# One transformer layer on eight cores: the attention's side matmuls dealt out anew over the steps of a unit

### What does this kernel compute?

```python
def _layernorm(x, eps=1e-5):                       # over the last axis
    return (x - mean(x)) / sqrt(var(x) + eps)
def attn(x):              # x [8, 2048, 1024]; 8 heads of 256, kv latent of 64
    q = (x @ Wq.T).reshape(b, t, 8, 256)
    kv = x @ Wkv_down.T
    k, v = (kv @ Wk_up.T), (kv @ Wv_up.T)          # per head
    a = softmax(einsum('bqhd,bkhd->bhqk', q, k) / 16)
    return einsum('bhqk,bkhd->bqhd', a, v) @ Wo.T
def ffn(x):               # hidden 3072, integer weights / 127
    return (silu(x @ Wg.T) * (x @ Wu.T)) @ Wd.T
x = x + attn(_layernorm(x))
x = x + ffn(_layernorm(x))
```

### What does the change do?

Values go by 2, 3 and 3 steps in h = 5 to 10 instead of 4 and then 2. Queries and projections stand beside each other in pairs in every unit after the first of the stage, with a side load of one to three pairs in the steps that have one; a unit's first half of both is begun in the unit before. In the stage's first unit (u = 4) the queries stand alone, as before. LN2's sums, which stood in pairs (mean beside mean of squares) in the last steps of p = 3 and in p = 0, now stand alone, four matmuls of one row half in each of h = 9 to 12, the mean in p = 1 and the mean of squares in p = 2; those of the third block come after the second feed-forward unit, with all 128 rows. ScalarE's two small operations for the reciprocal deviation move from p = 0, h = 10, to p = 3, h = 2. MEAN gets a buffer of its own. VectorE's order follows; `second_mean` is split in two.

```diff
-    MEAN = RDEN
+    MEAN = hid_f[:, 6144:6656]
...
-                if h in (0, 1, 2) and u > 0:
-                    values(s - 4 + h % 2, s - 2 + h % 2, 1 - h % 2)
-                if h in (5, 6):
-                    values(u * NKC, u * NKC + 4, 1 - h % 2)
-                if h > 6:
-                    values(s - 4 + h % 2, s - 2 + h % 2, 1 - h % 2)
+                turn = 1 - h % 2
+                if u > 0 and h < 3 or h > 10:
+                    values(s - 4 + h % 2, s - 2 + h % 2, turn)
+                elif h in (5, 6):
+                    values(u * NKC, u * NKC + 2, turn)
+                elif h in (7, 8):
+                    values(u * NKC + 2, u * NKC + 5, turn)
+                elif h in (9, 10):
+                    values(u * NKC + 5, u * NKC + 8, turn)
...
-            def query_rows(u, c, turn):
-                rows = ROWS[turn]
+            def rows_of(M, turn):
+                return ROWS[turn if M is M0 else 1 - turn]
+            def query_rows(u, c, turn, M=M0):
+                rows = rows_of(M, turn)
...
-            def mean_rows(tb, c, turn):
-                rows = ROWS[1 - turn]
+            def mean_rows(tb, c, M, turn):
+                rows = rows_of(M, turn)
                 e.wait_ge(g_xb, tb * NCH + c + 1)
-                m = e.matmul(M1, avg[rows, :], xh_at(c, tb)[rows, :],
+                m = e.matmul(M, avg[rows, :], xh_at(c, tb)[rows, :],
...
+            def queries_beside(u, cs, turn, tb, o, ps):
+                follow()
+                for i in range(max(len(cs), len(ps))):
+                    if turn == 1 and i < len(ps):
+                        m = project_rows(tb, o, ps[i], turn)
+                    if i < len(cs):
+                        m = query_rows(u, cs[i], turn)
+                    if turn == 0 and i < len(ps):
+                        m = project_rows(tb, o, ps[i], turn)
+                return m
...
             for u in range(NPAIR, NU):
                 tb, p = u // NPAIR - 1, u % NPAIR
                 w = tb * NCH
+                first = 13 if p in (1, 2) else 11
                 for h in range(NKC):
                     turn = 1 - h % 2
                     attend(u, h)
+                    if h == 0 and NPAIR < u < NU - 1:
+                        queries_beside(u + 1, (2, 3), turn, tb - (p == 0), 2 * ((u - 1) % NPAIR),
+                                       (2, 3)).then_inc(p_turn, 1)
+                        turns += 1
+                    if h == 0 and u == NU - 1:
+                        follow()
+                        for q in (2, 3):
+                            project_rows(tb, 4, q, turn)
+                            project_rows(tb, 5, q, turn, M0)
+                    if u == NPAIR and 3 <= h <= 8:
+                        if h == 3:
                             e.wait_ge(v_msb, NPAIR)
+                            e.wait_ge(v_qp, u + 1)
+                        follow()
+                        for c in ((0, 1, 2), (3, 4, 5), (6, 7))[(h - 3) // 2]:
+                            m = query_rows(u + 1, c, turn, M1)
+                        if h < 8:
                             m.then_inc(p_turn, 1)
                             turns += 1
+                    if NPAIR < u < NU - 1 and 3 <= h <= 6:
+                        o = (NCH - 1, 1, 3, 5)[p]
+                        if h == 3:
+                            e.wait_ge(v_wo, w + (0, 1, 3, 5)[p] if p else w - 1)
+                        m = queries_beside(u + 1, (4, 5, 6) if h < 5 else (7,), turn, tb - (p == 0), o,
+                                           (0, 1, 2) if h < 5 else (3,))
+                        if h < 6:
                             m.then_inc(p_turn, 1)
                             turns += 1
+                    if u == NU - 1 and 3 <= h <= 6:
+                        if h == 3:
+                            e.wait_ge(v_wo, w + 6)
                         follow()
+                        for q in ((0, 1, 2) if h < 5 else (3,)):
+                            if turn == 0:
+                                project_rows(tb, 7, q, turn, M0)
+                                m = project_rows(tb, 6, q, turn)
+                            else:
+                                project_rows(tb, 6, q, turn)
+                                m = project_rows(tb, 7, q, turn, M0)
+                        if h < 6:
                             m.then_inc(p_turn, 1)
                             turns += 1
+                    if tb > 0 and p in (1, 2) and 9 <= h <= 12:
+                        if h == 9:
+                            e.wait_ge(v_wo, w + 2 * p)
                         follow()
+                        for c in range(4 * ((h - 9) // 2), 4 * ((h - 9) // 2) + 4):
+                            m = (mean_rows if p == 1 else mean_sq_rows)(tb - 1, c, M1, turn)
+                        if h < 12:
+                            m.then_inc(p_turn, 1)
+                            turns += 1
+                    if h == first and u < NU - 1:
+                        e.wait_ge(v_qp, u + 2)
+                        e.wait_ge(v_wo, w + 2 * p)
+                        if p == 1:
+                            e.wait_ge(v_mean, tb)
+                        if p == 2:
+                            e.wait_ge(v_var, NTB + tb)
+                    if h >= first and u < NU - 1:
+                        qs = ((2, 3) if h == 15 else (0, 1) if p in (1, 2) else ((h - 11) // 2,))
+                        if u + 2 < NU:
+                            m = queries_beside(u + 2, qs, turn, tb, 2 * p, qs)
+                        else:
+                            follow()
+                            for q in qs:
+                                if turn == 0:
+                                    project_rows(tb, 5, q, turn, M0)
+                                    m = project_rows(tb, 4, q, turn)
+                                else:
+                                    project_rows(tb, 4, q, turn)
+                                    m = project_rows(tb, 5, q, turn, M0)
                         m.then_inc(p_turn, 1)
                         turns += 1
...
-            tb = NTB - 2
             values(NSTEP - 4, NSTEP - 2, 1)
-            follow()
-            for c in (2, 3):
-                mean_rows(tb, c, 1)
-                m = mean_sq_rows(tb, c, 1)
-            m.then_inc(p_turn, 1)
-            turns += 1
             values(NSTEP - 2, NSTEP, 0)
-            follow()
-            for c in range(4, NCH):
-                mean_sq_rows(tb, c, 0)
-                m = mean_rows(tb, c, 0)
-            m.then_inc(p_turn, 1)
-            turns += 1
             values(NSTEP - 2, NSTEP, 1)
-            follow()
-            for c in range(4, NCH):
-                mean_rows(tb, c, 1)
-                mean_sq_rows(tb, c, 1)
-            for n in range(4):
-                gate_up(n)
+            gate_up(0)
+            gate_up(1)
+            e.wait_ge(v_wo, (NTB - 1) * NCH)
+            e.wait_ge(g_xb, (NTB - 1) * NCH)
+            mean(2 * NTB - 2, M1)
+            e.wait_ge(g_sq, (NTB - 1) * NCH)
+            mean_sq(2 * NTB - 2, M0, SQ2)
+            gate_up(2)
+            gate_up(3)
...
-                if u >= 2 * NPAIR and u % NPAIR == 0 and kc == 10:
+                if u >= 2 * NPAIR and u % NPAIR == 3 and kc == 2:
...
-                if p in (1, 2):
-                    residual(tb, 3 * p - 3, M1)
+                if u > NPAIR:
+                    residual(tb - (p == 0), 2 * ((u - 1) % NPAIR), M1)
+                if u == NU - 1:
+                    residual(tb, 5, M0)
                 sums(u - 1)
-                if p == 0 and tb > 0:
-                    second_mean(tb - 1, M1)
-                    second_var(tb - 1, M0)
                 weight_sums(u - 1)
-                if p > 0:
-                    residual(tb, (0, 1, 4, 6)[p], M1)
+                if u == NU - 1:
+                    residual(tb, 6, M1)
+                    residual(tb, 7, M0)
+                else:
+                    queries(u + 1, M1 if u == NPAIR else M0)
+                    if u > NPAIR:
+                        residual(tb - (p == 0), (NCH - 1, 1, 3, 5)[p], M1)
                 one_over(u - 1, 0)
                 one_over(u - 1, 1)
                 attended(u - 1)
-                if u + 1 < NU:
-                    queries(u + 1, M0)
-                if p > 0:
-                    residual(tb, (1, 2, 5, 7)[p], M1)
                 if p == 1 and tb > 0:
+                    second_mean(tb - 1, M1)
+                    second_mean_square(tb - 1)
+                if p == 2 and tb > 0:
+                    second_var(tb - 1, M1)
+                if p == 2 and tb > 0:
                     second_centre(tb - 1)
-                if p == 2 and tb > 0:
+                if p == 3 and tb > 0:
                     second_norm(tb - 1)
```

More of the change, by code:

```diff
@@ L401, in follow @@
                     e.wait_ge(p_turn, turns)
-            def query_rows(u, c, turn):
-                rows = ROWS[turn]
+            def rows_of(M, turn):
```

(107 more changed lines are left out.)

### What does the profiler show before the change?

One profiled execution on the slowest core, in us unless ns is written; L12 is line 12 of the kernel. 1 busy time (PEld: TensorE's weight loads), 2 busy tenths in 40 slices (PEclk: granted clock), 3 DMA queues, 4 the chain that ended last, 5 costly groups with the idle time before them and its releaser, 6 DMA issues.

```text
span 840.6 us, 14059 instructions; the slowest of 8 cores (838.0 to 840.6 us)
## 1 busy us (share of the span) xinstructions
PE 813.9 (97%) x4688; PEld 380.5 (45%) x4742; DVE 318.0 (38%) x405; ACT 332.5 (40%) x387; POOL 100.7 (12%) x153
## 2 busy tenths in 40 slices
PE   7799999999999999999999999999999999999998
PEld 3333335445545545444444444444444444444444
DVE  2645565545764665752222112222111222112222
ACT  2467889998998996231111110000111111110000
POOL 8000001310420332032010100000301010000000
PEclk9999999999999999999999999999999999999999
DMA  8999940000000003078222311000843131001223
GB/s 120 165 209 186 266 130 12 2 2 2 1 2 2 2 1 51 1 99 132 46 43 34 49 28 25 1 1 1 124 78 51 25 51 26 1 1 51 102 106 142
DMA packets 18880, 49.79 MB, mean 59 GB/s; under 512 B 1792, under 2 KB 2432, under 8 KB 17792
## 3 DMA queue, kind: packets, MB, share of 16 engines
q0 software_dynamic: 13824, 32.12, 24.6%
q1 hardware_dynamic: 4992, 16.78, 5.5%
HBM read 72.61 MB, written 8.39 MB: 96 GB/s over the span
## 4 chain that ended last, share of the span: by engine, by line
PE 93%; DMA 3%; issue 2%; ACT 1%; POOL 1%; DVE 0%; ACTq 0%; DVEq 0%; POOLq 0%
PE pm L718 19%; PE pu L379 14%; PE ps L641 13%; PE ps L646 13%; PE ps L355 8%; PE pu L646 7%; PE pu L641 7%; PE pm L418 4%; DMA xr<-wq 3%; PE pm L407 2%; ACT att L747 1%; PE pm L303 1%; PE pm L428 1%; PE pm L342 1%; PE pm L448 1%
## 5 line engine op out<-in xcount | busy, mean ns | idle before, releaser
L747 ACT ACTIVATE att<-ps 128x1024 bf16<-128x1024 f32 x256 | 250.3, 1028 | 40.5 <-PE ps L355 36.6
L718 PE MATMUL pm<-hid,att 128*128 128x512 bf16 x742 | 162.8, 379 | 0.7
L379 PE MATMUL pu<-att,kvt 64*128 64x512 bf16 x1024 | 156.5, 376 | 0.0
L778 ACT ACTIVATE kva<-ps 128x512 bf16<-128x512 f32 x64 | 38.0, 596 | 246.0 <-PE ps L641 246.0
L355 PE MATMUL ps<-att,kva 64*128 64x512 bf16 x512 | 108.8, 378 | 10.3 <-ACT att L747 3.2
L718 PEld LDWEIGHTS pm<-hid,att 128*128 128x128 bf16 x756 | 74.0, 98 | 89.2
L993 DVE SCALAR_TENSOR_TENSOR hid<-ps,kva 128x512 bf16<-128x512 f32 x64 | 44.1, 691 | 158.8 <-PE ps L646 158.8
L1033 DVE TENSOR_TENSOR xr<-pm,xr 128x512 f32<-128x512 f32 x63 | 43.6, 692 | 119.6 <-PE pm L718 119.6
L379 PEld LDWEIGHTS pu<-att,kvt 64*128 64x128 bf16 x1024 | 59.1, 93 | 44.7 <-issue 26.2
L355 PEld LDWEIGHTS ps<-att,kva 64*128 64x128 bf16 x512 | 31.6, 93 | 66.7 <-issue 52.1
L646 PE MATMUL ps<-xh,wat 128*128 128x512 bf16 x248 | 59.9, 379 | 0.4
(11 more groups left out here) (119 smaller groups left out, 694.2 us busy)
## 6 DMA issues: line engine op xcount, KB each, us to landing
xr<-x SPq DMA_DIRECT2D x4, 2048.0 KB, 14.3
out<-xr SPq DMA_DIRECT2D x7, 1024.0 KB, 4.5
att<-wd POOLq DMA_DIRECT2D x24, 256.0 KB, 12.2
xh<-x POOLq DMA_DIRECT2D x4, 1024.0 KB, 22.3
xr<-wq POOLq DMA_DIRECT2D x8, 512.0 KB, 40.3
hid<-wo POOLq DMA_DIRECT2D x8, 512.0 KB, 68.6
wgu<-wg POOLq DMA_DIRECT2D x12, 256.0 KB, 3.9
wgu<-wu POOLq DMA_DIRECT2D x12, 256.0 KB, 4.6
```

The source lines that it names most:

```text
L379: m = e.matmul((UA, UB)[hd], kvt[ROWS[r], kc * 192 + hd * 64:kc * 192 + hd * 64 + 128], PT[s % NP][ROWS[r], hd * 512:(hd + 1) * 512], star ...
L718: m = e.matmul((M0, M1)[i % 2], WD[:, c * 1024 + o * 128:c * 1024 + (o + 1) * 128], hid_at(c, tb), start=(c == 0), stop=(c == NHALF - 1))
L747: e.activation(PT[s % NP], PS[s % 2], AF.Exp, scale=SC_ATTN).then_inc(a_exp, 1)
L778: e.activation(SILU[n % 4], GU[n % 3][0], AF.Silu, scale=INV127).then_inc(a_silu, 1)
```

### What were the times without the change?

| | before |
|---|---|
| time, median of 3 | 841.65 us (841.5 to 842.22) |
| profiled execution: its own time, span | 842.16 us, 840.6 us |
| granted TensorE clock, eight cores | 0.996 to 1.0 |
| PE busy in the span | 813.9 us (97%) |
| ACT busy, DVE busy | 332.5 us (40%), 318.0 us (38%) |
| exponentials of the steps (L747) | 256, 1028 ns each, 40.5 us idle before them |

### What was expected?

In units 4 to 15 TensorE and the exponential limit by turns, with up to four pairs fitting under the exponential. Terms in us: 2.8 + 4 - 1.3 - 1.4, about 4 less; predicted 837.4 us, range 832.5 to 842.

### Did it help?

New time over old: 0.9955, so close to no change.

| | before | after |
|---|---|---|
| time, median of 4 runs each | 841.93 us | 838.43 us (836.61 to 839.1) |
| ratio, 95% interval | | 0.9955, 0.9938 to 0.9972 |
| span of the profiled execution, median of each die's cores | 839.2, 838.9 us | 834.8, 834.6 us |
| units 1 to 3 (median of the cores) | 54.59 us | 56.01 us |
| units 4 to 7 | 67.28 us | 62.61 us |

A forecast was written before the change was run, and what follows sets the result against it.

The forecast's parts named there:

- Units with p = 0 and 3, steps of four pairs: In units 4 to 15, most steps drop to four pairs; two such units take about 31.4 us, 5 us less.
- Units with p = 1 and 2 that carry LN2's sums: Four steps with the sums take about 6.2 us instead of 4.2; both units together about 37, 3.5 us more.
- The first block, which has no sums to carry: First block of units 4 to 15: without sums to carry, it gains about 4 us.
- The third block's sums behind the attention: At the end, 16 full matmuls stand where ten pairs stood: 1.3 us more.
- ScalarE's reciprocal deviation: Its operations move into steps that the exponential bounds: about 0.7 us more, twice.
- later blocks: Two later blocks gain about 1.4 us each, before about 0.7 us more, twice, for ScalarE's moved operations.
- The way to slower that was named: Unpaired sums and VectorE's wait at h = 13 cost 2 us in four units, even steps 1.0: about 845 us.

### Why was the prediction right, and where its steps were off?

A *unit* is a pair of heads on 512 queries, in 16 steps (h = 0 to 15); a step is a pair of score matmuls, an exponential, some value matmuls and the side matmuls dealt out by this change. p is the unit's place in its block of four. A half-row matmul takes 64 of TensorE's 128 rows, and two on different halves run beside each other as a pair. LN2's sums are the mean and the mean of squares for the second layer norm.

The main cause: the even distribution of the values, beside side matmuls that are dealt out over the same steps. TensorE and ScalarE pace the steps by turns, since only two score buffers stand between them, and steps over the exponential's 0.92 us are made good by the light ones behind them only in part. With values and side matmuls dealt out evenly a step of four pairs takes 0.86 us in h = 5 and 6. With the old four-and-two distribution of values put back in units 4 to 15, with the same matmuls in each unit, those two steps took 1.29 and 1.30 us, 0.75 over two exponentials, and the two light steps behind them 0.65 and 1.07, only 0.12 under; units 4 to 15 took 204.1 us instead of 198.6, and the kernel 842.28 us instead of 838.43, no faster than before the change. Evenness of the values is worth 5.5 us there; the change as a whole made those units 7.3 us shorter. What the even values would give with the side matmuls in their old places was not run.

The prediction was 4 us less, 837.4; measured were 838.43 against 841.93, 3.5 us less, and 4.3 in the cores' spans. Point by point:

- Units with p = 0 and 3, steps of four pairs: 31.4 us for two of them was predicted, from 36.6. They took 15.43 and 15.41, together 30.8. Right in size; the terms that the prediction named (twelve steps at 0.92, two at 1.08, 0.4 of waits) make only 13.6 us a unit, and the other two steps, 2.1 us, were not named. The even steps in h = 5 and 6 took 0.86 and not 0.92. The count also supposed that the two of a pair stand beside each other in the program; they need not: with a step's queries all ahead of its projections, or behind them, all twelve units together took only 2.3 us more.
- Units with p = 1 and 2 that carry LN2's sums: 3.5 us more for both was predicted; 3.1 in the second block and 2.9 in the third were measured. Four steps with lone sums took 5.65 us where 6.2 was predicted, and the same steps without sums 3.65 where 4.2 was. The difference, 2.0 us, was right; the price behind it wasn't. A lone half-row matmul does not cost a whole slot of 0.21 us: by an estimate, fourteen pairs at 0.213 are 2.99 us, and the other 2.66 us make 0.17 for each of the sixteen sums; the trace shows the next step's first score, on the free rows, starting ahead of the last sum. Whole matmuls in their place did not make these four steps shorter, 5.71 us with eight of them, because each change between half rows and whole ones costs some 0.10 us; but with h = 13 behind them five steps took 7.31 us instead of 7.59, and with the eight in three steps, so that a light one stood ahead of h = 13, 6.90, the kernel 834.64 us instead of 838.43.
- The first block, which has no sums to carry: 4 us less predicted, 4.7 measured (67.28 to 62.61).
- The third block's sums behind the attention: 1.3 us more predicted; from the last score matmul to the end 1.4 more were measured, 515.99 to 517.41.
- ScalarE's reciprocal deviation: 0.7 us a time was predicted. The second block's unit with p = 3, which holds it, took 16.48 us, the first block's, without it, 15.43: 1.05 us. That is the price of the two operations where they stand now; before the change they stood in a unit with p = 0, in a step of 2.15 us, and what the move alone cost was not taken apart.
- The step that was missing: the prediction took the change to act in units 4 to 15 alone. The values' distribution is shared by all units, and units 1 to 3 have whole query and fold matmuls in h = 8 and 10, where the new distribution puts more values. They grew from 54.59 to 56.01 us. With the old distribution in the first four units alone they took 54.59 again and the kernel 836.33 us. This 1.4 us was hidden in the sum by the first block's better gain and by later blocks that gained 1.45 and 1.2 us with ScalarE's operations counted in, where 0.7 was forecast. That the total came out so near is in part luck: some 1.9 us more gained than forecast in the twelve units stands against some 1.8 us lost ahead of them and behind them.
- The way to slower that was named, VectorE's mean and variance awaited at h = 13: it is there, but small. That step takes 1.94 to 2.31 us, and 1.44 and 1.32 in the units without sums, so 0.5 to 1.0 us and not 2; and the even steps, which that way would have had at 1.0 us, took 0.86. The wait does set a floor: with 14 of 16 sums left out the four steps fell by 2.0 us a unit, but h = 13 rose to 2.35 and more, and the twelve units gave back 5.0 us instead of 8.

The account in the cores' spans: 7.3 less in units 4 to 15, 1.4 more in units 1 to 3, 1.4 more behind the attention, some 0.3 more ahead of unit 1, where the cores differ by over 2 us; that is some 4.2 less.

Open: how much of the 1.8 us by which units 4 to 15 stay shorter with the old values belongs to the moved sums and how much to the earlier queries was not taken apart.

### What carries over to other kernels?

Where two engines hand work to each other through two buffers, count the work of every step, not of the loop: what heavy steps take over the pacing engine's time comes back in the light steps behind them only in part, here 0.12 of 0.75 us. When a helper that deals work out is changed, count all its callers, also those in stages that the change isn't meant for. Before small matmuls are merged into whole ones between half-row neighbours, add the cost of the change between the two to the price, here some 0.10 us each way.

### What did the runs show of the hardware that was not expected?

- Half-row matmuls and whole ones behind each other (LN2's sums as whole matmuls between the half-row scores and values): some 0.10 us lost at each change, 0.31 instead of 0.21 us from start to start.
- Two half-row matmuls of one half do not hold back the two of the other half that stand behind them in the program: they start 0.02 us apart, and the first of the other half starts ahead of the second of the one. Three did in one step, the other half starting 0.26 us behind, and not in another, 0.12 behind as with the two halves by turns; the difference stays open.
